# Reordered units and paced gathers in a cross-interaction kernel on one core

## The chip, the cores and the metric

The kernel runs on one core of one Trainium2 chip. The metric is device time in microseconds (us); lower is better. The core has a matmul engine (PE, with its weight loads shown apart as PEld), a vector engine (DVE), a scalar engine (ACT), a general engine that issues the gathers (POOL) and a queue engine that issues the other transfers (SP). Each runs its own list of instructions in order, and they meet through semaphores.

## What is computed

The reference is a recommendation model for 2048 samples: 16 embedding lookups, a cross interaction of these embeddings with 39 raw features, and three dense layers.

```python
e = jnp.stack([tbl_0[ids[:, 0]], ..., tbl_15[ids[:, 15]]], axis=1)      # 2048 x 16 x 16
A = jnp.repeat(x0, 16, axis=1)                                          # x0: 2048 x 39 x 16
Bm = jnp.repeat(e, 39, axis=2).reshape(b, 16 * 39, 16)
z = jnp.einsum('bnh,bnd,nk,khd,kd->bkh', A, Bm, alpha, w, hv[..., 0])
h = jnp.concatenate([z.reshape(b, 256), dense_ctx], axis=1)             # 272 wide
h = jnp.maximum(h @ W_top1 + b_top1, 0.0)                               # 512
h = jnp.maximum(h @ W_top2 + b_top2, 0.0)                               # 256
y = h @ W_top3
```

The tables have 1000, 1250, 12500 or 125000 rows of 16 numbers.

## The kernel before, in words

The batch is cut into eight halves of 256 samples (`NH = 8`), and the 39 features into five units of eight (`UH = 5`), so the loop has 40 steps (`STEPS`). Step s is unit s % 5 of half s // 5.

**Embeddings come in two ways.** Nine small tables (`HOT`) are held on chip in three bf16 parts each; PE picks their rows by a product with a one-hot plane (`pick_rows`, line 714), DVE makes the planes by comparing ids (`make_plane`, line 415) and sums the three parts into `e` (`keep_rows`, line 426). The other seven fields, and field 12 (`LATE`) in the first two halves, are gathered by POOL with indirect DMAs, one for each field and 128 samples (line 398). `GATHERED[n][j]` lists the fields of half n in three groups j; POOL waits for the ids and then issues all 116 gathers one behind the other. Each group has a semaphore of its own.

**The interaction.** ACT spreads `e` into windows (`spread_e`, line 552; it waits for `rows_kept` and for the groups of gathers up to its own). PE turns the windows into a PSUM bank (`turn_windows`, line 744), DVE multiplies them with a tile of `x0` (`multiply`, line 490), and PE contracts the product with prepared weights (`contract`, line 756) into `z_bank`. One fill of a bank serves two units (a pair) or the single one: the units go 0 and 1, 2 and 3, then 4 (`FILL_UNITS`). SP reloads the five x0 tiles, each after the products that read its predecessor.

**The dense layers.** Jobs named l1, l2 and l3 (`fill_t`, lines 677 to 698) run on PE one half behind the interaction, with ACT as the way out of PSUM (`empty`).

**The setup** before step 0: PE broadcasts ids (line 670), picks the rows of the first pack of tables (ten planes), works out the third parts of the second pack (`rest_sums`, lines 725 and 727), turns the first windows, makes 120 small matmuls for the weights (`sum_ab`, line 765), picks the second pack and makes the weights (line 778).

**The order of the work is written out by hand** in each engine's loop: `PLANES`, `KEEPS`, `JOBS` and `CONTRACTS` say what stands at which step, and the loop says in which order it stands there. A wait holds back all that is queued behind it on the same engine. The loop of PE, around which the change turns, is, shortened:

```python
if g in (1, 3):
    turn_windows(n, FILL_OF[g + 1])
elif g == 4 and n + 1 < NH:
    turn_windows(n + 1, 0)
# then l3 jobs, contract(...), picks if g in (1, 3), the other jobs, picks otherwise
```

`IDLE_TURNS` puts some transposes without use ahead of the first turns (line 736).

## Time and profile before

| | us |
|---|---|
| median of three runs | 342.14 (341.48 to 343.11) |
| the profiled execution | 341.91 |
| its span, first to last instruction | 340.1 |
| PE busy | 186.9 (55%) |
| DVE busy | 152.1 (45%) |
| POOL busy | 111.3 (33%) |
| ACT busy | 74.5 (22%) |

The numbers hereafter are us from the start of that span. Lines such as L714 are lines of the kernel before. In the timeline and waits, what stands behind an arrow is what ended the idle time; "issue" means that the profile shows nothing that the engine waited for. The busy share is a mean over very unlike stretches: the span is best read stretch by stretch.

### The profile page before, as it was taken

The page shows a single profiled execution, that of the slowest core. Times are in us where ns is not written, and L with a number is a line of the kernel's source. Part 1 is how long each engine was busy: PE and PEld are TensorE (multiplying, and loading weights), DVE is VectorE, ACT ScalarE, POOL GpSimd, SP SyncE. Part 2 cuts the span into 40 slices and gives each one's busy share as a digit, 9 for nine tenths or more (in the row PEclk, how much of TensorE's full clock was granted, in tenths as well). Part 3 has the DMA queues.
Part 4 walks back from the last instruction along what each step waited for, and adds up shares of the span by engine and source line. Part 5 has one row for each costly group of instructions (what it writes and reads, how often), then busy time and mean ns, then how long its engine had stood idle before and what let it go on. Part 6 is the DMA issues. An engine that isn't in the chain of part 4 may idle for free.

```text
span 340.1 us, 6034 instructions
## 1 busy us (share of the span) xinstructions
PE 186.9 (55%) x2626; PEld 136.6 (40%) x2626; DVE 152.1 (45%) x179; ACT 74.5 (22%) x201; POOL 111.3 (33%) x120
## 2 busy tenths in 40 slices
PE   5413000000000120001498899999999999999996
PEld 2311000000000010000386587787777777786664
DVE  5500000000000303100008989999999999978520
ACT  4300000000000100000152632534353523232222
POOL 4777777777777777750000000000000000000000
PEclk9555555555555555555599799999999999999999
DMA  5796910000000000500000327656665655640000
GB/s 104 300 226 195 253 27 7 6 7 7 7 7 6 7 9 7 129 6 0 0 2 4 138 113 194 251 140 203 197 203 184 175 230 126 251 123 2 2 0 0
DMA packets 14699, 32.70 MB, mean 96 GB/s; under 512 B 6620, under 2 KB 10569, under 8 KB 11593
## 3 DMA queue, kind: packets, MB, share of 16 engines
q1 hardware_dynamic: 9579, 31.04, 30.0%
q0 software_dynamic: 3712, 0.96, 3.0%
q10 hardware_dynamic: 1382, 0.34, 0.5%
q8 instruction: 20, 0.33, 0.4%
q14 instruction: 6, 0.04, 0.0%
HBM read 32.28 MB, written 0.05 MB: 95 GB/s over the span
## 4 chain that ended last, share of the span: by engine, by line
PE 50%; issue 43%; ACT 5%; ACTq 1%; DVE 0%
PE bank L714 11%; PE bank L756 10%; PE bank L684 9%; PE bank L690 7%; PE bank L744 3%; PE bank L677 3%; PE bank L765 2%; ACT ids_b L523 2%; PE bank L736 1%; ACT tower L529 1%; PE bank L778 1%; PE bank L698 1%; PE bank L670 1%; PE bank L725 1%; ACT parts L578 1%
## 5 line engine op out<-in xcount | busy, mean ns | idle before, releaser
L398 POOL DMA_INDIRECT e<-tbl_dram,ids_all x116 | 111.1, 957 | 38.6 <-issue 35.1
L490 DVE TENSOR_TENSOR prod<-x,bank 128x2048 f32<-128x2048 f32 x40 | 91.0, 2283 | 28.4 <-remote 17.0
L426 DVE TENSOR_REDUCE e<-bank 128x32 f32<-128x96 f32 (+2 forms) x30 | 9.7, 384 | 133.0 <-remote 97.6
L744 PE MATMUL bank<-consts,e_cols 128*128 128x128 f32 x80 | 15.2, 307 | 80.1 <-issue 80.1
L415 DVE TENSOR_SCALAR onehot<-ids_b 125x2304 bf16<-125x2304 f16 (+3 forms) x88 | 50.5, 624 | 7.7 <-ACT ids_b L523 5.6
L714 PE MATMUL bank<-parts,onehot 125*128 125x48 bf16 x1240 | 40.7, 186 | 14.7 <-issue 12.5
L714 PEld LDWEIGHTS bank<-parts,onehot 125*128 125x128 bf16 x1240 | 38.1, 98 | 20.5 <-issue 12.8
L744 PEld LDWEIGHTS bank<-consts,e_cols 128*128 128x128 f32 x80 | 11.1, 196 | 81.8 <-issue 81.6
L552 ACT COPY e_cols<-e 128x128 f32<-128x128 f32 x80 | 18.6, 303 | 106.7 <-issue 101.9
L756 PE MATMUL bank<-prod,m_w 128*32 128x256 f32 x640 | 39.0, 384 | 0.0
L690 PE MATMUL bank<-tower,w 128*128 128x256 f32 x128 | 32.2, 386 | 0.5
L684 PE MATMUL bank<-tower,w_z 128*128 128x256 f32 x128 | 31.5, 390 | 0.0
L765 PE MATMUL bank<-prod,alpha_p 128*32 128x128 bf16 x120 | 8.4, 303 | 38.0 <-issue 38.0
L690 PEld LDWEIGHTS bank<-tower,w 128*128 128x128 f32 x128 | 23.2, 190 | 6.6 <-ACT tower L529 3.7
L684 PEld LDWEIGHTS bank<-tower,w_z 128*128 128x128 f32 x128 | 23.1, 190 | 5.6 <-ACT tower L582 2.3
L756 PEld LDWEIGHTS bank<-prod,m_w 128*32 128x32 f32 x640 | 19.1, 111 | 13.1 <-issue 2.8
L765 PEld LDWEIGHTS bank<-prod,alpha_p 128*32 128x32 bf16 x120 | 4.6, 135 | 42.0 <-issue 42.0
L529 ACT ACTIVATE tower<-bank,b_w 128x256 f32<-128x256 f32 x32 | 13.4, 471 | 36.3 <-PE bank L684 36.3
L531 ACT ACTIVATE tower<-bank,b_w 128x256 f32<-128x256 f32 x16 | 7.6, 475 | 30.3 <-PE bank L690 30.3
L523 ACT ACTIVATE ids_b<-bank,row_of 125x512 f16<-125x512 f32 (+1 forms) x20 | 11.4, 622 | 10.2 <-PE bank L670 9.3
L567 ACT COPY tower<-bank 128x128 f32<-128x128 f32 x10 | 1.9, 286 | 45.9 <-PE bank L765 45.9
L559 ACT ACTIVATE ids_b<-ids_b,row_of 125x1024 f16<-125x1024 f16 (+1 forms) x8 | 9.6, 1247 | 4.0 <-DMA ids_b<-ids_half_dram 4.0
(50 smaller groups left out, 79.5 us busy)
## 6 DMA issues: line engine op xcount, KB each, us to landing
x<-x_dram SPq DMA_DIRECT2D x16, 1024.0 KB
x<-x_dram SPq DMA_DIRECT2D x16, 512.0 KB
ids_b<-ids_half_dram SPq DMA_DIRECT2D x4, 576.0 KB, 7.4
e<-tbl_dram,ids_all POOLq DMA_INDIRECT x116
prod<-windows_c_dram SPq DMA_DIRECT2D x1, 768.0 KB
prod<-windows_c_dram SPq DMA_DIRECT2D x1, 512.0 KB
w_z<-w_z_dram SPq DMA_DIRECT2D x1, 512.0 KB
w<-w_dram SPq DMA_DIRECT2D x1, 512.0 KB
```

What stands on the lines that cost most here:

```text
L398: nc.gpsimd.indirect_dma_start(out=e[:, tile, f * D:(f + 1) * D], out_offset=None, in_=t[f"tbl_{f}"][:, :], in_offset=bass.IndirectOffsetO ...
L415: nc.vector.tensor_scalar(onehot[:, at % NPLANE, lo:hi, :], ids_b[0:TP, n % 2, lo:hi, :], float(k), None, ALU.is_equal).then_inc(hot_made, 1)
L490: nc.vector.tensor_tensor(prod[:, s % NPROD, :].rearrange("p (q b) -> p q b", q=HP), x0[:, tile % NX, :].rearrange("p (q b) -> p q b", q=H ...
L523: made = nc.scalar.activation(ids_b[0:TP, n % 2, cols[0]:cols[-1] + 1, :].rearrange("p f b -> p (f b)"), src[0:TP, (cols[0] - m) * HB:(col ...
L529: made = nc.scalar.activation(h1[:, block, :], src[:, i * HB:(i + 1) * HB], ACT.Relu, bias=b1[:, block:block + 1])
L552: made = nc.scalar.copy(dst, src)
L684: made = nc.tensor.matmul(out[:, i * HB:(i + 1) * HB], w1_z[:, a, w], z_t[:, n % 2, a, :], start=False, stop=a == 1, skip_group_check=True)
L690: made = nc.tensor.matmul(out[:, 0:HB], w2[:, k, m * P:(m + 1) * P], h1[:, k, :], start=k == 0, stop=k == 3)
L714: made = nc.tensor.matmul(out, onehot[:, PLANE_AT[n, lo, k] % NPLANE, j, bt * P:(bt + 1) * P], parts[:, KT_AT[f] + k, :, :], start=k == 0 ...
L744: made = nc.tensor.transpose(win_bank[j][:, i * HB + bt * P:i * HB + (bt + 1) * P], src, ident)
L756: made = nc.tensor.matmul(z_bank[q * ZW:(q + 1) * ZW, a * HB:(a + 1) * HB], m_w[:, g, hp * ZW:(hp + 1) * ZW], prod[:, s % NPROD, hp * HB:( ...
L765: made = nc.tensor.matmul(ab_bank[ft][q * 2 * K:(q + 1) * 2 * K, ab_at[ft]:ab_at[ft] + P], alpha_p[:, ft, part, (1 - odd) * K:(3 - odd) * ...
```

## The change

The units of a half go in the order 0, 1, 4, 2, 3 (`UNIT_OF`): the first fill is a pair, the second the single unit, the third a pair. x0 tiles, gather groups and window blocks follow: group 0 has fields 0 to 6, group 1 fields 13 to 15, group 2 fields 7 to 12. Field 12 is no longer late: all nine small tables are picked from half 0 on, in two packs (4, 1, 2, 5 and 12, 7, 10, 13, 15), while in the last half fields 13 and 15 are gathered. POOL's gathers of half n now wait for products: group 0 for product 5(n-1) - 1, group 1 for 5(n-1) + 1, group 2 for 5(n-1) + 2 (for half 1, group 0 has no wait). ACT spreads the pair (group 2) at step 1 of a half and the single unit at step 0. PE turns the single unit's window at step 0 behind the jobs and ahead of the picks, and the pair's at step 2; the turn for the single unit of half 0 stands at step 1, ahead of half 1's picks. Contractions of the last half are grouped as in the others. Cut to its core:

```diff
-HOT = [12, 1, 2, 5, 4, 7, 10, 13, 15]
-LATE, LATE_FROM = HOT[0], 2
+HOT = [4, 1, 2, 5, 12, 7, 10, 13, 15]
+N_LAST = 7
-PACKS = [HOT[1:1 + N_FIRST], HOT[1 + N_FIRST:], [LATE]]
+PACKS = [HOT[:N_FIRST], HOT[N_FIRST:]]
+def end_hot(n):
+    return N_LAST if n == NH - 1 else len(HOT)
...
-FILL_OF = [0, 0, 1, 1, 2]
-FILL_UNITS = [[0, 1], [2, 3], [4]]
+UNIT_OF = [0, 1, 4, 2, 3]
+FILL_OF = [0, 0, 1, 2, 2]
+FILL_STEPS = [[0, 1], [2], [3, 4]]
-TILE_LOADS = [1, 1, 2]
-TILE_ROWS = [32, 32, 16]
+TILE_LOADS = [1, 2, 1]
+TILE_ROWS = [32, 16, 32]
...
-GATHERED = [[[f for f in fs if f not in HOT[first_hot(n):]] for fs in ([0, 1, 2, 3, 4, 5, 6], [7, 8, 9, 10, 11, 12, 13], [14, 15])] for n in range(NH)]
+GATHERED = [[[f for f in fs if f not in HOT[:end_hot(n)]] for fs in ([0, 1, 2, 3, 4, 5, 6], [13, 14, 15], [7, 8, 9, 10, 11, 12])] for n in range(NH)]
...
-IDLE_TURNS = {(0, 1): 16, (0, 2): 4, (1, 0): 14}
-CONTRACTS = {1: [0, 1], 3: [2], 4: [3], 5: [4]}
-for _n in range(1, NH - 1):
+IDLE_TURNS = {(0, 1): 4, (0, 2): 16, (1, 0): 14}
+CONTRACTS = {2: [0, 1], 3: [2], 4: [3], 5: [4]}
+for _n in range(1, NH):
     CONTRACTS[UH * _n + 3] = [UH * _n, UH * _n + 1, UH * _n + 2]
     CONTRACTS[UH * _n + 5] = [UH * _n + 3, UH * _n + 4]
-for _s in range(UH * (NH - 1), STEPS):
-    CONTRACTS[_s + 1] = [_s]
+GATHERS_AFTER = [-1, 1, 2]
...
                 for j in range(3):
+                    if UH * (n - 1) + GATHERS_AFTER[j] > 0:
+                        pool.wait_ge(prod_made, UH * (n - 1) + GATHERS_AFTER[j])
                     for f in GATHERED[n][j]:
...
-                if g in (0, 2):
-                    spread_e(n, FILL_OF[g + 2])
+                if g in (0, 1):
+                    spread_e(n, g + 1)
...
-                if s == 1:
-                    for unit in CONTRACTS[1]:
+                if s == 2:
+                    for unit in CONTRACTS[2]:
                         contract(unit)
-                    for plane in PLANES[1][:FIRST_PICKS]:
+                    for plane in PLANES[1]:
                         pick_rows(*plane)
...
-                if g in (1, 3):
-                    turn_windows(n, FILL_OF[g + 1])
+                if s == 1 or g == 2:
+                    turn_windows(n, g)
                 elif g == 4 and n + 1 < NH:
                     turn_windows(n + 1, 0)
...
                 for job in JOBS.get(s, []):
                     if job[0] != "l3":
                         fill_t(job)
+                if g == 0 and n > 0:
+                    turn_windows(n, 1)
                 if g not in (1, 3):
                     for plane in planes:
                         pick_rows(*plane)
+            contract(CONTRACTS[STEPS][0])
             fill_t(JOBS[STEPS][0])
-            for unit in CONTRACTS[STEPS]:
-                contract(unit)
+            contract(CONTRACTS[STEPS][1])
```

## Rows read from the trace of the kernel before

**Rows 1.** The page's 40 slices of 8.5 us: busy tenths.

```profile
PE   5413000000000120001498899999999999999996
...
POOL 4777777777777777750000000000000000000000
```

**Rows 2.** Busy time by engine in single stretches (a half is 229.38 to 248.29).

```profile
core 0: us, PE busy (x) PEld busy (x) DVE busy (x) ACT busy (x) POOL busy (x), PEclk, DMA share, GB/s
...
33.00:113.00 80.00, 0.62 (x2) 0.18 (x1) 0.00 (x0) 0.00 (x0) 60.49 (x65) 0.50 0.21 40
...
168.00:172.00 4.00, 4.00 (x117) 3.47 (x110) 0.00 (x0) 2.38 (x11) 0.00 (x0) 0.55 0.02 4
...
229.38:248.29 18.91, 18.84 (x313) 14.60 (x310) 18.26 (x20) 7.83 (x20) 0.00 (x0) 1.00 0.65 201
...
322.00:340.10 18.10, 14.71 (x132) 10.14 (x130) 2.29 (x1) 4.59 (x11) 0.00 (x0) 0.97 0.00 0
```

**Rows 3.** Waits: who waited for whom, us in total, times, longest.

```profile
DVE e L426 <- remote: 97.6, 1, 97.6
...
PE bank L744 <- issue: 80.1, 1, 80.1
```

**Rows 4.** PE's timeline, 10 to 35 us: start, us, instruction, count, idle before.

```profile
10.85 2.44 PE L714 MATMUL bank<-parts,onehot 125*128 125x48 bf16 x51 [1.86 <-ACT parts L578]
...
28.23 0.20 PE L714 MATMUL bank<-parts,onehot 125*128 125x48 bf16 x1 [1.87 <-issue]
28.94 1.20 PE L725 MATMUL bank<-table,consts 125*125 125x512 f32 x1 [0.51 <-issue]
32.02 1.01 PE L725 MATMUL bank<-table,consts 125*125 125x512 f32 x1 [1.88 <-issue]
34.13 0.59 PE L727 MATMUL bank<-parts,neg_ident 125*125 125x512 bf16 x1 [1.09 <-issue]
```

**Rows 5.** PE's timeline, 113 to 186 us.

```profile
114.80 1.13 PE L744 MATMUL bank<-consts,e_cols 128*128 128x128 f32 x4 [80.09 <-issue]
...
145.43 0.27 PE L765 MATMUL bank<-prod,alpha_p 128*32 128x128 bf16 x1 [2.53 <-issue]
...
167.12 0.27 PE L765 MATMUL bank<-prod,alpha_p 128*32 128x128 bf16 x1 [1.11 <-issue]
167.83 2.21 PE L765 MATMUL bank<-prod,alpha_p 128*32 128x128 bf16 x74 [0.44 <-issue]
...
170.59 2.15 PE L714 MATMUL bank<-parts,onehot 125*128 125x48 bf16 x64
...
184.96 0.64 PE L744 MATMUL bank<-consts,e_cols 128*128 128x128 f32 x4
```

**Rows 6.** POOL's timeline: first, twentieth and last of 116 gathers.

```profile
4.00 1.52 POOL L398 DMA_INDIRECT e<-tbl_dram,ids_all  x1 [3.56 <-DMA ids_all<-ids_dram]
...
28.94 0.95 POOL L398 DMA_INDIRECT e<-tbl_dram,ids_all  x1 [0.30 <-issue]
...
149.18 0.95 POOL L398 DMA_INDIRECT e<-tbl_dram,ids_all  x1 [0.31 <-issue]
```

**Rows 7.** SP's timeline, two of its transfers.

```profile
31.99 0.70 SPq L348 DMA_DIRECT2D ctx_x<-w_ctx_dram  x1
...
34.10 0.69 SPq L373 DMA_DIRECT2D w<-w_dram  x1
```

**Rows 8.** DVE's timeline, 113 to 186 us.

```profile
113.72 2.15 DVE L415 TENSOR_SCALAR onehot<-ids_b 125x1024 bf16<-125x1024 f16 x6
132.91 4.49 DVE L490 TENSOR_TENSOR prod<-x,bank 128x2048 f32<-128x2048 f32 x2 [17.05 <-remote]
...
185.70 2.29 DVE L490 TENSOR_TENSOR prod<-x,bank 128x2048 f32<-128x2048 f32 x1 [1.25 <-issue]
```

**Rows 9.** The page's costliest groups: busy us, mean ns of one, idle before.

```profile
L490 DVE TENSOR_TENSOR prod<-x,bank 128x2048 f32<-128x2048 f32 x40 | 91.0, 2283 | 28.4 <-remote 17.0 <-issue 8.0 <-PE bank L744 3.3
```

More of the change, by code:

```diff
@@ L93 @@
 EC = max(window_start(f) for f in range(8 * FT)) + CW
+assert max(window_start(f) for f in range(16)) + CW <= 7 * D and min(window_start(f) for f in range(32, F)) >= 13 * D
 AT_IDENT, AT_H_MASK, AT_K_MASK, AT_ROW = 0, P, 3 * P, 3 * P + K
@@ L119 @@
 PLANES_BY = {n: max(at for at, plane in enumerate(ALL_PLANES) if plane[0] == n) + 1 for n in range(NH)}
-FIRST_PLANES = sum(lo == 1 for n, lo, hi, k in ALL_PLANES if n == 0)
+FIRST_PLANES = sum(n == 0 and lo < N_FIRST for n, lo, hi, k in ALL_PLANES)
 def kept_at(n, p):
@@ L130 @@
 PE_IDS = 4
-JOBS = {BEFORE: [("ids", n, j) for n in range(2) for j in range(1, len(HOT), 2)]}
+JOBS = {BEFORE: [("ids", n, j) for n in range(2) for j in range(0, len(HOT), 2)]}
 for _n in range(2, PE_IDS):
@@ L420, in keep_rows @@
                 for p in packs:
-                    for first, places, fields, apart in SUM_RUNS[p]:
-                        if SUMS[p][first] == LATE and n < LATE_FROM:
-                            continue
+                    for first, places, fields, apart in (SUM_RUNS if n < NH - 1 else LAST_RUNS)[p]:
                         src = bass.AP(o_bank[p], first * D, [[512, P], [3 * SUM_W, 2], [fields * D, places], [1, fields * D], [SUM_W, 3]])
@@ L543, in spread_e @@
                     act.wait_ge(win_turned, fill_at(n - 2, j) + 1)
-                if n == 0 and j == 2:
+                if n == 0 and j == 1:
                     act.wait_ge(padded, 1)
-                for ft in range(2 * j, min(2 * j + 2, FT)):
+                for ft in FILL_BLOCKS[j]:
                     base, inner = WINDOWS[ft]
@@ L575, in keep_part @@
                 else:
-                    act.wait_ge([first_left, table_rest, late_left][p], n)
-                left = table[:, at:at + PACK_K[p], :] if n == 0 else [first_rest[n - 1], table_left, late_rest[:, n - 1]][p]
-                nc.scalar.copy(parts[:, at:at + PACK_K[p], n, :], left).then_inc(table_split, 1)
+                    act.wait_ge([first_left, table_rest][p], n)
+                for ks, left in [(ks, table[:, ks, :])] if n == 0 else [(ks, first_rest[n - 1])] if p == 0 else TABLES_LEFT:
+                    made = nc.scalar.copy(parts[:, ks, n, :], left)
+                made.then_inc(table_split, 1)
             def keep_z(n):
@@ L724, in rest_sums @@
                     pe.wait_ge(neg_made, 1)
-                    nc.tensor.matmul(table_left, ident[0:TP, 0:TP], table[:, ks, :], start=True, stop=False, skip_group_check=True)
+                    for ks, left in TABLES_LEFT:
+                        nc.tensor.matmul(left, ident[0:TP, 0:TP], table[:, ks, :], start=True, stop=False, skip_group_check=True)
                 pe.wait_ge(table_split, 3 + n + 1)
-                nc.tensor.matmul(table_left, neg_ident[:], parts[:, ks, n, :], start=False, stop=True, skip_group_check=True).then_inc(table_rest, 1)
+                for ks, left in TABLES_LEFT:
+                    made = nc.tensor.matmul(left, neg_ident[:], parts[:, ks, n, :], start=False, stop=True, skip_group_check=True)
+                made.then_inc(table_rest, 1)
             def turn_windows(n, j):
@@ L823, in _ @@
                         contract(unit)
-                if g in (1, 3):
-                    turn_windows(n, FILL_OF[g + 1])
+                if s == 1 or g == 2:
+                    turn_windows(n, g)
                 elif g == 4 and n + 1 < NH:
                     turn_windows(n + 1, 0)
-                planes = PLANES.get(s - 1, [])[FIRST_PICKS if s == 2 else 0:] if s > 1 else []
+                planes = PLANES.get(s - 1, []) if s > 2 else []
+                units = CONTRACTS.get(s, []) if s not in (0, 2, 4) else []
+                if s == UH * (NH - 1):
+                    contract(units[0])
+                    units = units[1:]
                 for job in JOBS.get(s, []):
@@ L832, in _ @@
                         fill_t(job)
-                if s > 1 and s != 4:
-                    for unit in CONTRACTS.get(s, []):
-                        contract(unit)
+                for unit in units:
+                    contract(unit)
                 if g in (1, 3):
```

113 lines of the change are left out of this document (54 added, 59 removed).

## The prediction, made before the changed kernel ran

> **What bounds the kernel now.** I read four views in this order. The digits of 40 slices first [rows 1]: PE works in the first slices, does next to nothing from slice 5 to slice 19, and is full from slice 20 on; POOL is at 7 tenths through exactly the empty stretch. Half of the execution is thus not matmul work at all. The stretches by engine say the same in numbers [rows 2]: from 33 to 113 us PE is busy 0.62 of 80 us, while a whole half-chunk of the steady loop (229.38 to 248.29) keeps it busy 18.84 of 18.91 us. So there are two regimes: a dead stretch up to about 168, and behind it a loop in which PE sets the pace and every us that PE loses is lost.
>
> The waits [rows 3] name who stands still in the dead stretch: DVE 97.6 us before its first row sum, PE 80.1 us before its first window turn. That row sum waits for the ten planes of picks of the first pack. PE's records show all 76 pick pairs as begun by 28.4 [rows 4], yet the sum starts at 113.2: a PE record tells when an instruction was taken in, and its completion lags. PE is therefore not waiting for data; it is crawling. How slowly is seen at the other end of the stretch [rows 5]: single matmuls come 2.80 us apart (the one at 145.43: 2.53 idle and 0.27 work), then 1.38 apart (the one at 167.12), four and two times 0.70. SP, a different engine, keeps the same beat (31.99 to 34.10 is 3 x 0.70) [rows 7]. Then at 167.83 the next 74 matmuls come in 2.21 us. Whatever holds PE lets go at once.
>
> What runs exactly then is the gathers [rows 6]: 116 of them, one each 1.25 us (0.95 work, 0.30 idle), from 4.0 to 150.1, with no wait between them. Two beats for each gather would be 1.40 us, and 116 x 1.40 = 162.4 us, which from about 5.0 (inside the first gather) ends at 167.4: between the last slow and the first fast record (167.12 and 167.83). The lag at the end fits too: the excess of 1.40 over 1.25, times 116, is 17.4 us behind the last gather's end. I take as the model: **each gather takes two beats of 0.70 us of something shared, and PE crawls as long as gathers are outstanding there.** Nothing in the trace names the thing shared. The timed runs (341.48 to 343.11) agree with the profiled execution (341.91), so the stretch is in all of them. That is why the second half of the change, the hold, decides, and the reordering is small.
>
> **The change part by part.** I sum against the profiled execution, 341.91: span 340.10 and 1.81 around it; the median of the runs, 342.14, is 0.23 above.
>
> *The hold, at the start.* POOL now issues the 14 gathers of half 0 and six of half 1, 20 in all, the last from about 28.9 [rows 6], and then waits for the first product. 20 x 1.40 = 28.0, so the crawl ends near 33.0 in place of 167.4. What PE has left there: at 2.8 us a pair, the 80 us up to 113.2 stand for some 29 pick pairs; at full pace 29 x 2.44/51 = 1.4 us [rows 4]. Then the rest sums, 1.20 + 1.01 + 0.59 = 2.8 [rows 4], with 160 more columns beside 512 (the second pack now holds five fields) 3.7; the first turn 1.13; the second rest sum 0.9 with the same columns; 120 sums at 2.21/74 each, 3.6; one id job 0.55 (170.04 to 170.59); 84 pick pairs (64 before) at 2.15/64, 2.8 [rows 5]. Together 14.1: the second pack's picks end at 33.0 + 14.1 = 47.1, where they ended at 172.7 before. Behind that point before had 340.1 - 172.7 = 167.4 us.
>
> *The hold, first release.* The first product ends near 41.5 (first turn at 39.2, product 2.28 [rows 9]) and lets two gathers go, the second product six more: 8 x 1.40 = 11.2 us in which PE crawls. Not at once: at the start of before PE took 51 pairs at full pace (10.85 to 13.29) although some six gathers had been issued [rows 4]. I give each burst that much free work: here 51 x 0.03 = 1.5, so 9.7 us are lost.
>
> *The hold, in the loop.* For halves 2 to 7 a burst of six goes out one product before the half ahead begins, two (six in the last half) two products later, six more one product after that. The last two bursts run into each other, since the product between needs nothing new of PE. So per half 6 x 1.40 = 8.4 and 8 x 1.40 = 11.2 us. The free work is 51 pairs at the loop's 313 in 18.91 [rows 2], 3.1 us. Lost: 5.3 + 8.1 = 13.4 a half, six times 80.4, and 5.6 for the four more gathers of the last half: 86.0. Bounds: nothing at all if bursts so short are swallowed, and 134.4 (96 x 1.40, first release included) if PE gets no free work. I take the value with the free work, as it is the only row that shows PE beside a fresh run of gathers.
>
> *The clock.* Behind the crawl PE runs at a granted 0.55 from 168 to 172 [rows 2], the lower level for some 3.6 of 4 us. Four turns took 1.13 us at 0.50 and 0.64 at 1.00 [rows 5], so 3.6 us there lose 1.6. If every one of 13 stalls costs that, 20; if none, 0. I take 10.
>
> *The order of the units, and the places of spread, turn and picks.* In before the third product starts at 185.70 [rows 8], behind a turn that stands after 96 pick pairs; that turn now comes first. But PE is busy nearly throughout this stage, so only its gaps can be won: 1 us. The last stretch has 18.10 - 14.71 = 3.4 us in which PE is free [rows 2], most of it the chain of layers 1 to 3 that no order removes; the last fill is now a pair and its turn stands earlier: 1 us. In the loop 0.07 us a half is free: nothing. Together -2, between -5 and +1.
>
> *Edits at nothing.* Field 12 is picked in the first two halves (+40 pairs), fields 13 and 15 gathered in the last (-32), at some 30 ns each: +0.2. The gathers stay 116. The splits of the late table go from DVE and ACT where PE sets the pace; if PE did not, they would give back some 1.5 us. The new wait on POOL holds only later gathers, as POOL does nothing else; ACT's spread waits for those, DVE and PE for the spread. A burst of six takes 7.5 us to issue and is due four products later (15.1 us at 18.91/5): that cover is gone only if a product takes under half its present time. SP's reloads of x0 follow the new steps with the same bytes.
>
> *A rule against the change.* The hold puts gathers beside products and planes, which until now ran after them. Where they did meet, two products took 4.49 us and six planes 2.15 [rows 8], against 2.283 a product on the whole [rows 9]: no slowing, so I add nothing. The Trainium skill (GPSIMD Engine Reference, section Specifications) says that POOL's SBUF interface is shared with VectorE and that two-port modes or two SBUF inputs contend. By that rule planes would slow beside each gather and the sum would grow; these rows don't show it.
>
> **Sum.** 47.1 + 9.7 + 167.4 + 86.0 + 10 - 2 + 1.8 = 320.0, forecast **320**.
>
> **The rivals.** *Bursts are swallowed* (chance 0.20). The crawl of before came under a stream without a pause, and got deep only after some ten gathers (by 28.23 PE takes single pairs 1.87 us apart [rows 4]); a burst of six to eight with a pause behind it may never get there. Then 47.1 + 167.4 - 2 + 1.8 = 214. Against it: the thinning starts at 13.3, about when the seventh gather goes out, and the three bursts of a half nearly touch. The Trainium skill (NOTIFIC — the notification-queue block, section Constraints, capacities, measured rates) puts some 500 trace records into that block before it pushes back on engines; if the beat is of that block, this rival is what its figure gives, and no row can show the block.
>
> *One beat a gather* (0.07): unqueued gathers cost 0.70. First release 5.6 - 1.5 = 4.1; a half (4.2 - 3.1) + (5.6 - 3.1) = 3.6, six times 21.6, and 2.8: 214 + 28.5 = 242.
>
> *The dead time only moves, and grows: slower* (0.16). Work and crawl overlapped hardly at all in before: 5 + 162.4 + 172.7 = 340.1. If a burst that meets a busy PE leaves it no free work, the loop pays all 134.4, with the clock 20: 47.1 + 167.4 + 134.4 + 20 - 2 + 1.8 = 369. Its place is the loop, its price the 3.1 us of free work in each of 13 bursts and the second half of the clock. It decides where the free work falls under 1.4 us a burst: 13 x 1.7 = 22 more than my sum is 342. Just there, within half a percent of before, lies 0.05.
>
> *The hold does nothing* would need gathers that are not the cause: the crawl would then stay at the start and 340 come out again; the match of 167.4 speaks against it, and it is within those 0.05.
>
> **How the numbers follow.** The forecast (285 to 338) has 0.52; 214 has 0.20, 242 0.07, no change 0.05, slower 0.16. Faster by over 0.5%: 0.79; within 0.5%, about what a measurement of this kernel can tell from no change: 0.05; slower: 0.16. The range must reach down to 214 and up to where the stalls take all free work without the clock, 349: 210 to 352.
>
> **What would show it.** Right: POOL's records in groups of 20, 8, then 6 and 8; the 120 sums in one piece near 40 us; in the loop PE gaps of 5 to 8 us behind each group, ended by "issue", in steps of 0.70, and a half of some 32 us. Wrong: halves of 18.9 us with gathers inside them (the first rival), gaps with a granted clock of 1.00 throughout (no clock term), or a crawl that outlasts 33 us although POOL is still.

## The result, and the profile after

The changed kernel takes **296.4 us** (median of 10 runs, 288.3 to 299.7) against 342.1 before; ratio 0.847, 95% interval 0.842 to 0.851. The forecast was 320, in a range of 210 to 352: the right side, but a fall of 46 us where 22 were forecast. The executions of the changed kernel spread over 11 us and the ratio goes by the fastest of them; the profiled one, read below, took 294.65 (span 292.7 and 1.95 around it), and what is said of single terms is said of it.

The 40 slices of the page of the changed kernel, and its costliest groups:

```profile
PE   6417497796977593997859494896759794699995
...
POOL 4774437007366455034642546025550737300000
...
L409 POOL DMA_INDIRECT e<-tbl_dram,ids_all x116 | 116.7, 1006 | 135.4 <-DVE prod L498 96.0
L498 DVE TENSOR_TENSOR prod<-x,bank 128x2048 f32<-128x2048 f32 x40 | 91.2, 2283 | 72.9 <-issue 36.4
```

Against [rows 1] there is no dead stretch any more: PE works from the first slice on, but it is nowhere full for long, and POOL works in portions up to slice 35. The products cost 2283 ns on average, as before [rows 9]; before them DVE now sits idle for 73 us in all, where it was 28.4.

The stretches of the changed kernel (us; then busy time of each engine and number of instructions, granted clock, DMA share, GB/s). The cuts are the starts of the 1st, 6th, 11th and 31st product, that is of halves 0, 1, 2 and 6:

```profile
0.00:38.19 38.19, 19.79 (x246) 11.69 (x247) 13.66 (x39) 12.62 (x35) 20.27 (x24) 0.96 0.79 206
38.19:74.82 36.63, 30.07 (x381) 22.43 (x378) 22.07 (x26) 12.25 (x33) 13.72 (x14) 0.76 0.45 123
74.82:102.05 27.23, 20.11 (x323) 15.73 (x322) 21.27 (x23) 8.39 (x21) 15.29 (x14) 0.91 0.49 151
102.05:235.29 133.24, 102.76 (x1247) 74.82 (x1247) 72.87 (x72) 28.72 (x81) 56.28 (x56) 0.84 0.37 112
235.29:292.70 57.41, 47.80 (x458) 31.64 (x454) 24.32 (x15) 14.15 (x42) 11.32 (x12) 0.87 0.08 23
```

Four whole halves now take 133.24 us, 33.3 each, where one took 18.9 [rows 2]. The loop is slower by three quarters; what is won is the dead stretch alone.

POOL in the changed kernel (start, us, instruction, idle before and what ended it):

```profile
25.64 0.94 POOL L409 DMA_INDIRECT e<-tbl_dram,ids_all  x1 [3.78 <-DMA ids_all<-ids_dram]
...
32.27 0.94 POOL L409 DMA_INDIRECT e<-tbl_dram,ids_all  x1 [0.30 <-issue]
40.74 0.94 POOL L409 DMA_INDIRECT e<-tbl_dram,ids_all  x1 [7.53 <-DVE prod L498]
...
49.48 1.09 POOL L409 DMA_INDIRECT e<-tbl_dram,ids_all  x1 [0.30 <-issue]
65.82 0.94 POOL L409 DMA_INDIRECT e<-tbl_dram,ids_all  x1 [15.25 <-DVE prod L498]
```

The first 14 gathers end at 21.85, the last of them started at 20.91. Then POOL waits 3.78 us for the ids of the later halves, issues six more, and only then comes the hold: two and six behind the first two products, the next six behind the fourth. PE beside them:

```profile
23.74 0.20 PE L718 MATMUL bank<-parts,onehot 125*128 125x48 bf16 x1 [0.46 <-issue]
24.41 0.96 PE L718 MATMUL bank<-parts,onehot 125*128 125x48 bf16 x20 [0.47 <-issue]
...
37.43 3.54 PE L718 MATMUL bank<-parts,onehot 125*128 125x48 bf16 x84
...
96.01 0.27 PE L718 MATMUL bank<-parts,onehot 125*128 125x48 bf16 x4 [0.47 <-issue]
96.77 0.30 PE L718 MATMUL bank<-parts,onehot 125*128 125x48 bf16 x5 [0.49 <-issue]
...
99.20 0.36 PE L718 MATMUL bank<-parts,onehot 125*128 125x48 bf16 x5 [1.11 <-issue]
```

At 24.41 PE is let go: 14 gathers at 1.40 us from 5.0 would be 24.6. Behind the fast start steps near 0.70 us are back, ended by "issue", four or five picks at a time (96.01 to 96.77 is 0.76, and 1.11 idle stands before 99.20). So each burst does stall PE, as forecast; what it costs where is the question.

### The profile page after: what moved, and what is told of

The parts are those of the page before. It is cut to its first block, busy times and chain, and to the rows that moved or that the text cites. A ratio compares the mean times of both kernels' runs of the same rounds, so it can differ in the third digit from the quotient of the medians.

```text
span 292.7 us, 6069 instructions
## 1 busy us (share of the span) xinstructions
PE 220.5 (75%) x2640; PEld 156.3 (53%) x2640; DVE 154.2 (53%) x173; ACT 76.1 (26%) x212; POOL 116.9 (40%) x120
## 3 DMA queue, kind: packets, MB, share of 16 engines
q0 software_dynamic: 3712, 0.96, 3.4%
## 4 chain that ended last, share of the span: by engine, by line
PE 62%; issue 15%; another core or an unknown queue 15%; ACT 5%; DMA 1%; ACTq 0%; DVE 0%
PE bank L718 14%; PE bank L763 12%; PE bank L690 12%; PE bank L696 11%; PE bank L751 4%; PE bank L676 3%; PE bank L683 2%; PE bank L742 1%; ACT tower L535 1%; PE bank L772 1%; PE bank L785 1%; PE bank L729 1%; DMA id<-consts_dram 1%; ACT m_w L596 1%
## 5 line engine op out<-in xcount | busy, mean ns | idle before, releaser
L409 POOL DMA_INDIRECT e<-tbl_dram,ids_all x116 | 116.7, 1006 | 135.4 <-DVE prod L498 96.0
L498 DVE TENSOR_TENSOR prod<-x,bank 128x2048 f32<-128x2048 f32 x40 | 91.2, 2283 | 72.9 <-issue 36.4
L718 PE MATMUL bank<-parts,onehot 125*128 125x48 bf16 x1248 | 50.0, 193 | 33.5 <-issue 33.2
L426 DVE TENSOR_SCALAR onehot<-ids_b 125x2304 bf16<-125x2304 f16 (+5 forms) x90 | 51.9, 624 | 26.3 <-PE bank L718 10.7
L690 PE MATMUL bank<-tower,w_z 128*128 128x256 f32 x128 | 40.0, 465 | 13.4 <-ACT tower L591 10.8
L763 PE MATMUL bank<-prod,m_w 128*32 128x256 f32 x640 | 47.2, 410 | 1.5 <-issue 0.6
L696 PE MATMUL bank<-tower,w 128*128 128x256 f32 x128 | 38.5, 447 | 5.5 <-ACT tower L535 3.7
L690 PEld LDWEIGHTS bank<-tower,w_z 128*128 128x128 f32 x128 | 27.8, 229 | 21.1 <-ACT tower L591 12.9
L696 PEld LDWEIGHTS bank<-tower,w 128*128 128x128 f32 x128 | 27.7, 229 | 12.3 <-ACT tower L535 5.3
L763 PEld LDWEIGHTS bank<-prod,m_w 128*32 128x32 f32 x640 | 20.6, 116 | 20.9 <-issue 12.4
L535 ACT ACTIVATE tower<-bank,b_w 128x256 f32<-128x256 f32 x32 | 13.4, 470 | 60.4 <-PE bank L690 41.1
L435 DVE TENSOR_REDUCE e<-bank 128x128 f32<-128x384 f32 (+3 forms) x24 | 9.4, 443 | 20.1 <-remote 11.6
L751 PE MATMUL bank<-consts,e_cols 128*128 128x128 f32 x80 | 17.6, 335 | 1.5 <-ACT e_cols L558 1.0
L529 ACT ACTIVATE ids_b<-bank,row_of 125x256 f16<-125x256 f32 (+1 forms) x28 | 13.3, 531 | 16.3 <-PE bank L676 15.3
L751 PEld LDWEIGHTS bank<-consts,e_cols 128*128 128x128 f32 x80 | 13.4, 204 | 6.8 <-issue 4.6
L676 PE MATMUL bank<-ids_half,pick 9*125 9x256 f16 x36 | 9.1, 367 | 7.9 <-issue 4.5
L676 PEld LDWEIGHTS bank<-ids_half,pick 9*125 9x125 f16 x36 | 4.7, 168 | 12.2 <-issue 7.1
L591 ACT COPY tower<-bank 128x512 f32<-128x512 f32 x8 | 4.7, 585 | 20.8 <-remote 15.0
L566 ACT ACTIVATE ids_b<-ids_b,row_of 125x1024 f16<-125x1024 f16 (+2 forms) x12 | 9.9, 890 | 0.0
```

The lines of the kernel that those rows point to most:

```text
L409: nc.gpsimd.indirect_dma_start(out=e[:, tile, f * D:(f + 1) * D], out_offset=None, in_=t[f"tbl_{f}"][:, :], in_offset=bass.IndirectOffsetO ...
L426: nc.vector.tensor_scalar(onehot[:, at % NPLANE, lo:hi, :], ids_b[0:TP, n % 2, lo:hi, :], float(k), None, ALU.is_equal).then_inc(hot_made, 1)
L498: nc.vector.tensor_tensor(prod[:, s % NPROD, :].rearrange("p (q b) -> p q b", q=HP), x0[:, tile % NX, :].rearrange("p (q b) -> p q b", q=H ...
L529: made = nc.scalar.activation(ids_b[0:TP, n % 2, cols[0]:cols[-1] + 1, :].rearrange("p f b -> p (f b)"), src[0:TP, (cols[0] - m) * HB:(col ...
L535: made = nc.scalar.activation(h1[:, block, :], src[:, i * HB:(i + 1) * HB], ACT.Relu, bias=b1[:, block:block + 1])
L676: made = nc.tensor.matmul(out[0:TP, (f - m) * HB:(f - m + 1) * HB], pick[:, f:f + 1].to_broadcast([len(HOT), TP]), ids_half[:, n * HB:(n + ...
```

## The experiments

Differences between products are starts of L498 (or its like) on DVE. A kernel's time is the median of its runs. The edits are cut to their core.

### Which half of the change counts

**The hold alone**, in the kernel before:

```diff
                 for j in range(3):
+                    if UH * (n - 1) + (-1, 1, 2)[j] > 0:
+                        pool.wait_ge(prod_made, UH * (n - 1) + (-1, 1, 2)[j])
```

> The kernel before with the hold alone: its own unit order and gather groups, and POOL waiting for products 5(n-1)-1, 5(n-1)+1 and 5(n-1)+2 ahead of the groups of half n. Theory of the prediction (the crawl is the gathers' doing, the hold decides): the whole step from 342 to 296 comes from here, so 294 to 302 us, PE full speed by about 25 to 37 us. Rival (the unit order and the earlier turns carry a good part): above 315 us.

Measured 304.95 us, ratio 0.892 (0.889 to 0.895). With the old groups its bursts are of 6, 6 and 2 gathers, not 6, 2 and 6. **The order alone**: the same two lines taken out of the changed kernel.

> The changed kernel without the waits on POOL. Theory of the prediction: 116 gathers in one stream again, the crawl lasts to about 167 us, time 336 to 344 us. Rival (order carries): below 325 us.

Measured 342.86 us, ratio 1.001 (0.998 to 1.004). The crawl is back in full; its slices:

```profile
PE   6437211000000000100389899999999999999996
```

Behind the crawl, though, a half is quicker than in [rows 2]; one of them by engine:

```profile
242.35:260.45 18.10, 18.10 (x300) 14.38 (x296) 18.10 (x19) 7.88 (x21) 0.00 (x0) 1.00 0.62 208
```

PE needs 18.10 us for it where it was 18.91, and DVE has no idle time in it. In turn the first product starts only at 168.79 us, behind the crawl, where before had done two products inside it at 132.91 [rows 8].

So the hold is what changes the time. Yet with the hold the order is worth 8.6 us, not 2. Is it the place of the turn?

```diff
                     for plane in PLANES[1]:
                         pick_rows(*plane)
+                    turn_windows(0, 1)
-                if s == 1 or g == 2:
+                if g == 2:
```

> The changed kernel with one of its moves undone: the turn of the single unit of half 0 stands behind the 90 pick pairs of half 1 again, as in the kernel before. The prediction gave the moves of the order 1 us at the start. If the turn's place is what makes the changed kernel faster than the hold alone (296.4 against 305.0), this lands at 302 to 308 us; if the early turn is covered anyway, 294 to 298 us.

Measured 293.74 us: the turn's place gives nothing. Or the four gathers of field 12 that the change moves from the first halves to the last? In the hold alone these are left out, and the field set to zero:

```diff
-GATHERED = [[[f for f in fs if f not in HOT[first_hot(n):]] ...
+GATHERED = [[[f for f in fs if f not in HOT] ...
```

> The kernel before with the hold, and without the four gathers of field 12 in halves 0 and 1 (that field is zero there: left out). It asks where the 8.6 us between the hold alone (305.0) and the whole change (296.4) come from. Theory A (the four early gathers, which the change moves to the last half: 4 x 1.40 us or more on the path of the start): 293 to 300 us. Theory B (order of units, spreads and packs): 303 to 306 us.

Measured 303.0 us (299.7 to 306.7), 2 less than the hold alone by the medians, 3 to 5 by its two shorter executions: part of the 8.6 at most, and how much is unclear. What tells more are the two orders with no gather in the way, which two of the runs below give (plain transfers in the old order, no later gathers in the new one); all columns are of one profiled execution each. Us by products, and what the gathers add in each order:

| from, to | old order, none | hold alone | added | new order, none | changed | added |
|---|---|---|---|---|---|---|
| 1st to 6th product | 36.2 | 46.8 | 10.6 | 34.7 | 36.6 | 1.9 |
| 6th to 11th | 20.9 | 34.1 | 13.2 | 20.8 | 27.2 | 6.4 |
| 11th to 31st | 75.3 | 128.3 | 53.0 | 71.4 | 133.2 | 61.8 |
| 31st to the end | 46.4 | 54.7 | 8.3 | 45.2 | 57.4 | 12.2 |
| sum | 178.8 | 263.9 | 85.1 | 172.1 | 254.4 | 82.3 |

The spans of the two held kernels differ by 10.1 us (302.8 and 292.7): 6.7 are the new order itself, most of it 0.8 to 1 us in each half; 2.8 are the gathers, which cost the new order less at the start and more in the loop; the rest lies ahead of the first product. With the order alone the 6.7 are lost again, as more of the setup is left behind the crawl.

### What a gather takes, and who pays

**Half the rows** of each gather, in the kernel before:

```diff
-  out=e[:, tile, f * D:(f + 1) * D], ... ids_all[:, tile, f:f + 1]
+  out=e[0:64, tile, f * D:(f + 1) * D], ... ids_all[0:64, tile, f:f + 1]
```

> The kernel before, gathers unheld, each gather of 64 rows in place of 128 (the other 64 samples get zeros there, set once by DVE in its idle time: half of the gathered rows are left out). Theory A (what is shared is taken by the row): a gather takes 0.70 us of it, under the 1.25 us that POOL needs to issue one, so there is no backlog; PE is free well ahead of 100 us and the time falls below 260 us. Theory B (by the gather, however many rows it has): crawl to about 167 us as before, 338 to 346 us.

Measured 341.82 us, ratio 0.998 (0.995 to 1.001): theory B. The trace is sharper than the time. Its last gather and PE at the end of the crawl:

```profile
143.58 0.90 POOL L398 DMA_INDIRECT e<-tbl_dram,ids_all  x1 [0.30 <-issue]
144.79 0.91 POOL L398 DMA_INDIRECT e<-tbl_dram,ids_all  x1 [0.30 <-issue]
```

```profile
167.49 2.11 PE L767 MATMUL bank<-prod,alpha_p 128*32 128x128 bf16 x71 [1.11 <-issue]
```

Two stretches of [rows 2] in the same run:

```profile
33.00:113.00 80.00, 1.28 (x5) 0.88 (x5) 2.57 (x7) 1.50 (x5) 59.87 (x67) 1.00 0.18 35
168.00:172.00 4.00, 4.00 (x110) 3.47 (x101) 0.00 (x0) 2.15 (x11) 0.00 (x0) 1.00 0.02 4
```

POOL is faster here (1.21 us a gather in place of 1.25) and done at 145.70 instead of 150.13 [rows 6], and the crawl still ends at 167.49 (167.83 before [rows 5]). 116 x 1.40 from 5.0 is 167.4 in both: the 1.40 us go by the gather, neither by POOL's pace nor by rows. The clock says something too: here it was granted in full (1.00, of the two levels of 1.2 and 2.4 GHz the upper), also in the 4 us behind the crawl, and the third product starts at 185.63, against 185.70 with 0.50 and 0.55 [rows 2, 8]. The lower clock is not what makes the crawl, and cost nothing there. The timed runs of the kernel before agree: a mean granted clock of 0.752 (341.41 us) or 0.995 (341.65).

**Plain transfers** of the same size, from the same queue, in place of the lookups (kernel before):

```diff
-  nc.gpsimd.indirect_dma_start(out=e[:, tile, f * D:(f + 1) * D], ...)
+  nc.gpsimd.dma_start(e[:, tile, f * D:(f + 1) * D], t[f"tbl_{f}"][0:P, :])
```

> The kernel before with each of POOL's 116 gathers replaced by a plain transfer from the same queue of the first 128 rows of the same table (the lookup of the gathered fields is left out). Theory A (any transfer that POOL issues takes two beats of 0.70 us): crawl to about 167 us, 335 to 345 us. Theory B (the lookup itself is what is shared): no crawl, PE in full from about 20 us, 190 to 215 us.

Measured **197.26 us**: no crawl. POOL's timeline, and the line of its queue on the page (packets, MB, share of 16 engines), of this run and of that with half the rows:

```profile
23.44 57.98 POOL L398 DMA_DIRECT2D e<-tbl_dram  x100 [10.07 <-DMA ids_all<-ids_dram]
```

```profile
q0 software_dynamic: 3712, 0.96, 4.2%
```

```profile
q0 software_dynamic: 3712, 0.48, 2.0%
```

These come out every 0.58 us (57.98 us for 100), twice as fast as the gathers, and leave the same number of packets in the same queue, without holding PE. So it is not POOL's transfers, their packets or their landing; it is the indirect instruction itself. What it occupies for 1.40 us no row of these traces names, and it stays open; so does whether the recording of the instructions has a part in it, which the prediction raised with its first rival.

**No gathers behind half 0** in the changed kernel (their fields zero, the waits for them taken out):

```diff
-            for n in range(NH):
+            for n in range(1):
```

> The changed kernel with the gathers of halves 1 to 7 left out (their fields are zeros); what is left are the 14 of half 0. Both theories: no stall behind 25 us, halves of 18.1 us, so 38.2 to the first product as in the changed kernel and 172.1 from there to the end as with the order alone: 212 us, 205 to 218. A second cause of stalls in the loop (the waits of the new order, x0 transfers) would show as more than 220 us.

Measured 204.6 us (203.0 to 212.7; the profile is of one of 211.6), halves of 18.1. From the first product to the end the profile has 172.2 us, the same as with the order alone (340.9 - 168.79 = 172.1). So the later gathers are what makes the loop of the changed kernel slow: 102 of them add 82 us (table above), 0.8 each.

### Bursts, or a spacing

**Portions of three**, in place of 6, 2, 6:

```diff
-  if UH * (n - 1) + GATHERS_AFTER[j] > 0: pool.wait_ge(prod_made, UH * (n - 1) + GATHERS_AFTER[j])
+  due = UH * (n - 1) + (GATHERS_AFTER[j] if n < 2 else 5 * at // count - 2)   # for each gather
```

> The changed kernel with the 14 gathers of a half (from half 2 on) let go in portions of 3, 3, 3, 3, 2, one portion a product from product 5(n-1)-2 to 5(n-1)+2, in place of 6, 2, 6; same gathers, same last release. Theory of the prediction (a burst has 3.1 us of free work, then costs 1.40 us a gather): 3 x 1.40 - 3.1 = 1.1 us a product, 5.5 a half in place of 13.4, so about 48 us less: 245 to 255 us. Rival (no free work that a pause buys back: every gather costs PE the same wherever it stands): 290 to 300 us as before.

Measured 274.2 us (271.1 to 280.3): 22 us won where 48 were expected, between the two theories. From the 11th to the 31st product it is 30.0 us a half. **Each gather by itself**, behind the products and planes of DVE in turn:

```diff
+  pool.wait_ge(*marks[at * len(marks) // count])   # marks: 5 products, some 10 planes a half
```

> The changed kernel with each gather from half 2 on let go by itself: 14 (18 in the last half) spread evenly over the marks that DVE leaves in five steps (each product, each plane behind it). Bursts theory, with the free work now read from two loops (mean half from the tenth product to the thirtieth 33.3 us with bursts of 6 and 8, 30.0 us with five of 3, against 18.1 us with no gather beside it): one gather at a time costs less than its 1.40 us of free work, so halves fall to 18 to 21 us and the time to 225 to 245 us. Rival (a budget: what is shared is spent by the gather wherever it stands, and PE has only what is left of it): halves stay at 28 to 31 us, 265 to 280 us.

Measured 294.2 us, outside the ranges of both theories: the edit did not space the gathers. DVE leaves its marks in a bunch, so POOL again issues in a row: the 14 gathers from 123.06 to 144.06 stand 1.25 to 1.8 us apart but for one gap of 4.4, then none goes out for 11.6 us. A wait for the other engines' progress hardly paces them.

So POOL was given a **pause of its own** instead: no wait for products, and behind each gather from half 1 on one, two or four memsets of a scratch tile.

```diff
-  if UH * (n - 1) + GATHERS_AFTER[j] > 0: ...
+  for _ in range(2 if n > 0 else 0):
+      if pauses > 0: pool.wait_ge(idled, pauses)
+      nc.gpsimd.memset(idle[:], 0.0).then_inc(idled, 1)
+      pauses += 1
```

> The changed kernel without the waits for products; in their place POOL sets a scratch tile (128 x 240, estimated 0.21 us by 0.87 ns an element of its 3.12 us memset) once behind each gather from half 1 on, so that the stream has no bursts but a wider spacing: 1.25 to 1.55 us. Backlog theory (what is shared takes 1.40 us a gather and PE crawls only while gathers queue there): near the edge, so the time falls anywhere from 340 (under 1.40) to 230 (over it). Rival (PE is held for as long as gathers stream, at any spacing): the stretch lasts to some 24 + 102 x 1.25 to 1.55 = 150 to 180 us and the time is 320 to 355 us.

> The same with two memsets behind each gather: spacing 1.5 to 1.9 us, over the 1.40. Backlog theory: no queue can build up, PE keeps its pace, halves of 18 to 22 us, 212 to 240 us in all (the last gather near 24 + 102 x 1.7 = 197 us, just in time for the last half). Rival (held as long as gathers stream): 330 to 370 us.

> The same with four memsets: spacing 1.9 to 2.5 us. Backlog theory: PE keeps its pace, but POOL is now the bound: 14 gathers a half take 27 to 35 us, the last lands at 24 + 102 x 2.2 = 250 us, and some 30 us follow: 255 to 310 us with PE stalls ended by data, not by issue. Rival (held as long as gathers stream): above 340 us.

Measured 318.2, **256.3** and 328.8 us; the last two lie above the ranges of the backlog theory (to 240 and to 310) and below those of the rival. With one memset: the slices, POOL's step, and PE at the end of the crawl:

```profile
PE   6418222322247045476323899999999999999996
...
POOL 4757888888888888888885000000000000000000
```

```profile
31.21 0.95 POOL L410 DMA_INDIRECT e<-tbl_dram,ids_all  x1 [0.16 <-issue]
...
32.65 0.95 POOL L410 DMA_INDIRECT e<-tbl_dram,ids_all  x1 [0.16 <-issue]
...
171.52 0.95 POOL L410 DMA_INDIRECT e<-tbl_dram,ids_all  x1 [0.16 <-issue]
```

```profile
173.57 0.20 PE L724 MATMUL bank<-parts,onehot 125*128 125x48 bf16 x1 [1.11 <-issue]
173.70 1.11 PE L682 MATMUL bank<-ids_half,pick 9*125 9x256 f16 x4
```

With two: the slices, POOL's step, the stretches from the 11th to the 21st and from there to the 36th product, and the longest wait:

```profile
PE   5423869799499999999999389956896739607995
```

```profile
32.06 0.95 POOL L410 DMA_INDIRECT e<-tbl_dram,ids_all  x1 [0.15 <-issue]
...
33.84 0.95 POOL L410 DMA_INDIRECT e<-tbl_dram,ids_all  x1 [0.15 <-issue]
```

```profile
95.49:132.95 37.46, 36.58 (x588) 29.16 (x581) 37.46 (x38) 15.70 (x41) 33.68 (x53) 1.00 0.64 200
132.95:210.51 77.56, 58.29 (x792) 45.24 (x789) 50.20 (x47) 18.60 (x57) 69.02 (x122) 0.90 0.42 121
```

```profile
ACT e_cols L564 <- DMA e<-tbl_dram,ids_all: 46.2, 9, 9.5
```

With a gather every 1.43 us PE is held to 173.57, and the last gather ends at 172.47: no backlog is left at the end. PE is not dead beside them, only slow: from 30 to 171 us it is busy 53.2 us with 465 matmuls, where a half of the loop has 313 in 18.9. With one every 1.78 us PE is busy 36.58 of 37.46 us beside the gathers. That would fit 1.40 us a gather plus a share for PE's own instructions; it is argued, not shown. With two memsets POOL becomes the limit: from 133 us on ACT's spreads wait for the data (42.5 of the 46.2 us), and with four (one gather in 2.5 us) that is all: halves of 37 us.

### Towards a faster kernel

**One and two memsets in turn** (1.43 and 1.78):

> The changed kernel without the waits for products, with one and two memsets behind the gathers in turn from half 1 on: between the runs with one (1.43 us a gather while DVE is still, crawl) and with two (1.78 us, none). Backlog theory with a budget (1.40 us a gather, and PE's own work takes what two memsets left at most, 0.38 of 1.78): at 1.6 us the queue grows while PE is at full pace and PE is slowed a little, to halves of 20 to 23 us, but the last gather is out 18 us earlier: 238 to 252 us against 256.3. If the edge is sharper than that and 1.6 lies below it: 290 us or more.

Measured 237.1 us (233.1 to 237.9). **The kernel before, with nothing but a pause** of two memsets of 128 x 176:

> The kernel before with nothing changed but a pause: two memsets of a 128 x 176 scratch tile behind each gather from half 1 on, spacing estimated 1.65 us, no wait for products, its own order. Backlog theory: the crawl ends with half 0's gathers, no stall by issue behind it, time 245 to 265 us. Rival (the units' order is needed for the gathers to hide): over 280 us.

Measured **235.3 us**, ratio 0.690 (0.687 to 0.693), with the old order of units and no wait for a product. It has the lowest median here with nothing left out; the run before it had one execution of 233.1, under all of this one's (234.3 to 236.6), so the two are not told apart. Its slices, half 4 by engine, and POOL's step:

```profile
PE   6442140077988799999999999999999999969994
```

```profile
144.93:163.83 18.90, 18.83 (x313) 14.59 (x309) 18.90 (x20) 7.83 (x20) 16.76 (x31) 1.00 0.66 205
```

```profile
26.81 0.95 POOL L401 DMA_INDIRECT e<-tbl_dram,ids_all  x1 [0.16 <-issue]
...
28.48 0.95 POOL L401 DMA_INDIRECT e<-tbl_dram,ids_all  x1 [0.16 <-issue]
```

18.83 us of PE in 18.90, with gathers all the way: the loop of [rows 2] within a hundredth, at a step of 1.67 where DVE is still.

**Fewer gathers** (the last half picks all nine tables, 112 in place of 116; SP loads the later ids ahead of its first wait), first with two memsets, then in turn, then with four short ones:

```diff
-N_LAST = 7
+N_LAST = 9
+            sp.dma_start(ids_all[:, 2:, :], ...)      # ahead of sp.wait_ge(gathered[0][0], ...)
```

> The changed kernel without the waits for products, two memsets behind each gather from half 1 on, the last half picks all nine tables (112 gathers in place of 116), and SP loads the later ids ahead of its first wait. POOL is the bound behind half 3 in the run with 116, so four gathers of some 2.0 us and about 3 us of waiting for the ids come off the end: 244 to 249 us. Rival (the 32 more pick pairs and the crawl without a break at the start take it back): 253 to 258 us.

> The version that the runs point to: one and two memsets in turn behind the gathers from half 1 on, 112 gathers, the later ids loaded ahead of SP's first wait, no wait for products. The mean spacing with one and two in turn was 1.79 us with DVE at work (from 27.0 to 209.6 us), so the last of 98 paced gathers ends at 22.8 + 98 x 1.79 = 198 us, 25 us follow as in the run with 116: 222 to 228 us. Against it: at 1.6 us a crawl may come up again in the setup, where DVE is still, as there is no pause for the ids any more: 235 to 250 us.

> The same with four memsets of 128 x 8 in place of one or two of 128 x 240: a pause that hardly touches SBUF beside DVE (the memsets of 240 grew from 0.32 to up to 0.54 us with DVE at work). Estimated spacing 1.45 to 1.75 us, and steadier. If the spacing beside a busy DVE stays above the 1.6 that held: 216 to 226 us, POOL no longer the bound; if it falls under about 1.5: a crawl as with one memset, 300 us or more.

Measured 245.0, 243.7 and 238.7 us. The first is 11 us better than with 116, the second 6.5 worse than its like, as its expectation feared; the third misses its 226. Loading the ids early takes away POOL's break in the setup, so that the crawl of the first gathers is not cut: the first product comes at 41.5, 51.1 and 50.5 us, at 37.4 and 36.8 in the likes of the first two, which have the break. The last run puts the break back (ids where the change has them), with four short memsets in half 1 and three behind it:

> 112 gathers, short memsets of 128 x 8 behind each: four in half 1, where DVE is still much of the time, three from half 2 on, where DVE's work stretches gathers and memsets by itself (mean spacing 1.92 us with four); the later ids are loaded where the changed kernel loads them, so that POOL's break of some 3.5 us stands in the setup again. First product near 37 us in place of 50.5, the last gather at 26 + 14 x 1.9 + 84 x 1.75 = 200 us, 25 us behind it: 222 to 230 us. If three (spacing some 1.55 us where DVE is still) bring the crawl back in the loop: halves over 22 us, 240 us or more. If the break does nothing: 235 to 240 us.

Measured 251.5 us (243.6 to 254.2). The first product is back at 39.5, so the break brings the first product forward by 4 to 14 us, depending on the pause behind the gathers (11 with four short memsets); but three short memsets (1.54 us a gather) are too few in the loop, in the profiled execution (251.76) 25.2 us a half from the 11th to the 31st product.

Step of the gathers where DVE is still, their mean step between the 11th and the 31st product, where DVE stretches it, and what PE does beside them:

| step, us | mean in the loop | kernel | PE |
|---|---|---|---|
| 1.21 and 1.25 | | half the rows; before | crawl to 167.5 and 167.8, 22 and 18 us past the last gather |
| 1.43 | | one memset | slow to 173.6, 1 us past it |
| 1.54 | 1.73 | the last run | 25.2 us a half |
| 1.43 and 1.78 in turn | 1.86 | alternate; the same with 112 gathers | 19.4 and 20.9 us a half |
| 1.67 | 1.88 | before with a pause | 19.0 us a half (18.8 without gathers) |
| 1.70 | 2.04 | four short | 18.3 us a half (17.9 without) |

So a step that PE bears is one of some 1.9 us in the loop, not of 1.67: the memsets were set by the step where DVE is still, and the loop added the rest.

## Why the prediction was right and wrong

**Right: what holds PE.** The gathers cause the crawl (without the later ones 204.6, with plain transfers 197.3), each for 1.40 us, and the hold decides while the order alone changes nothing (1.001). The end of the crawl by 116 x 1.40 held at two paces of POOL (1.25 and 1.21 us), that by 14 x 1.40 in the changed kernel. With the order alone, where the wait for the ids cuts the stream too, 25.19 + 102 x 1.40 is 168.0, and PE is let go at 168.33.

**Right in the sum, by luck: the four full halves.** With the clock's share of eight of 13 stalls the prediction had 4 x 13.4 + 6.2 = 59.8 us for them; the gathers added 61.8. But the parts are off against each other, as the clock cost more. One kind of matmul in the changed kernel, behind a stall and a little later, and its groups on the pages of the changed kernel and of the run with no later gathers:

```profile
117.04 3.78 PE L690 MATMUL bank<-tower,w_z 128*128 128x256 f32 x8 [4.62 <-ACT tower L591]
...
122.68 1.97 PE L690 MATMUL bank<-tower,w_z 128*128 128x256 f32 x8
```

```profile
L690 PE MATMUL bank<-tower,w_z 128*128 128x256 f32 x128 | 40.0, 465 | 13.4 <-ACT tower L591 10.8
```

```profile
L691 PE MATMUL bank<-tower,w_z 128*128 128x256 f32 x128 | 31.4, 389 | 0.0
```

The first eight run at a granted 0.50 (117.04 to 120.61) after 4.62 us without work, the next eight at 1.00 (122.68 to 124.50). In the four halves 64 matmuls of L690 take 528 ns on average and 391 without later gathers, 72 of L696 464 and 379, 40 of L751 341 and 288: 17.0 us in all, where 6.2 stood. That leaves 44.8 for stalls where 53.6 stood, and some of the 44.8 is work put off from half 1 (below).

**Wrong: "20 x 1.40 = 28.0, so the crawl ends near 33.0".** The 20 early gathers were priced as one stream. The wait for the ids cuts it behind the 14th, and PE is free at 24.41. The six behind the break do cut the 120 sums into six pieces (29.63 to 36.89; "in one piece near 40" missed too), but without them the last six sums start as late as 35.82, and the first product at 37.52 where it is 38.19: they cost 0.7 us. The second pack's picks end at 37.43 + 3.54 = 40.97 where 47.1 stood: **6.1 us**. The wait stood in the code; the trace of before could not show it, as its 16 gathers of half 0 last until the ids are there. In the last runs the break brings the first product forward by 4 to 14 us.

**Wrong: the first stalls, priced like those of a full half.** Up to the 6th product the sum had 9.7 + 5.3 = 15.0 us of stalls, and the gathers added 1.9; in half 1 it had 13.4 and they added 6.4. Together **20.1 us**. The prediction took PE to be "busy nearly throughout this stage". In the new order without later gathers it is not: from 41.00 to 72.23 it is busy 27.03 us, and the 4.2 us of gaps can take part of the bursts. They can't take all. The work beside the first burst is also of few and long matmuls: the 20 of L785 take 5.29 us from 40.80 on, with gathers beside them, and 5.12 without. And the clock takes nothing more there: it is granted at 0.76 with the gathers and at 0.75 without. Which of these counts most is not shown. Half 1 is full (20.66 of 20.79), and part of what it seems to save is put off: PE has 323 records in it, 392 without gathers, and in the four halves behind it 1247 in place of 1167. At the mean pace of each stretch without gathers (an estimate) that is 3.6 us missing in half 1 and 4.9 too much behind it. The end was near: 13.7 forecast, 12.2 added.

**Wrong: the order's -2.** From the first product on, the new order takes 172.1 us and the old one 178.8 with no gather beside them; "in the loop 0.07 us a half is free: nothing" missed the largest part of that. But the sum joined the rest of before at the last pick, behind which before had 167.4, two products being done by then. In the new order the first product starts 2.8 us ahead of the last pick (38.19 and 40.97), so 169.3 stand against the 167.4: **+1.9** in place of -2.

**Too small: the clock's 10 us.** The place where the term was read does not bear it out: with half of the rows the clock stayed at 1.00 behind the crawl, and no tenth of a us came of it. In the loop it does count, and the four halves alone lost the 17.0 us above.

In sum: 40.97 + 167.4 + 1.9 + 82.3 + 1.95 around the span = 294.5. Of the 25.4 us between 320.0 and 294.65, 6.1 are the start, 23.4 the stalls with the clock (95.7 + 10 forecast, 82.3 added), and the order takes 3.9 of it back. So the step that failed first is the price of a burst, taken as the same wherever it falls: stalls far too dear at the start and in half 1, the clock too cheap in the loop.

**The free work of 3.1 us a burst** is no fixed size. 33.3 us less 14 x 1.40 leaves 13.7, so 18.1 - 13.7 = 4.4 us of PE's half were done inside two bursts; without the clock's 4.3 a half it would be 8.7, some 4.3 a burst (an estimate from the rows above). With five portions it is 30.0 - 19.6 = 10.4, thus 7.7; the same three kinds of matmul lose 9.4 us in the four halves there, 2.3 each, which makes 10.0 in five, 2.0 a portion. Shorter bursts have less of it, and the clock still falls: with that, portions of three gave 22 us and not 48.

**The rivals.** Bursts being swallowed (214) would have needed a spacing, not a pause between bursts: the changed kernel has POOL idle for products for 96 us in all, and its halves are 33.3 us all the same. One beat a gather (242) does not fit the crawls that end by 1.40. The slower case (369) stayed out: a burst kept more free work than 1.4 us. That the hold does nothing is out by the hold alone (0.892).

**The rule on SBUF.** The prediction weighed that planes might slow beside a gather. They did not (125x2304 planes take 756 ns in the changed kernel and 753 before), nor did the products (2283 ns in both). POOL did: in the run with four short memsets a group of four takes 0.61 us alone and here 1.69 beside planes, a gather 0.95 and here 1.48 (timelines of POOL and DVE):

```profile
100.74 0.95 POOL L410 DMA_INDIRECT e<-tbl_dram,ids_all  x1
101.70 1.69 POOL L417 MEMSET idle<- 128x8 f32 x4
...
105.23 1.48 POOL L410 DMA_INDIRECT e<-tbl_dram,ids_all  x1
```

```profile
98.29 2.27 DVE L504 TENSOR_TENSOR prod<-x,bank 128x2048 f32<-128x2048 f32 x1
...
101.60 1.42 DVE L432 TENSOR_SCALAR onehot<-ids_b 125x2304 bf16<-125x2304 f16 x2
...
105.13 2.16 DVE L432 TENSOR_SCALAR onehot<-ids_b 125x2304 bf16<-125x2304 f16 x3
```

Beside the product at 98.29 a group of four keeps its 0.61 (at 99.99). The Trainium skill (GPSIMD Engine Reference, section Specifications) says that POOL's SBUF interfaces are shared with VectorE and contend with its two-port modes or two SBUF inputs. The trace agrees in that POOL loses beside planes and not beside products. The planes lose too, beside longer memsets: 831 ns with two of 128 x 176. Here that even helps: it widens the spacing of the gathers when DVE works.

## What to carry to other kernels

When a slow stretch runs at its own fixed beat beside another engine's stream, change the stream's pace before its place: one gather every 1.67 us in place of 1.25 was worth 106 us, holding them behind products 37, and it needed no new order. A price of a stall is no constant: ask at each place which work meets it, what gaps are there and what the clock does behind it, and check the parts, as a sum can come out right while they are off. And look for breaks that the code has but the trace of before could not show.

## What was not expected of the hardware

- An indirect gather holds something for 1.40 us however many rows it has (128 or 64: crawl to 167.8 and 167.5), while a plain transfer of POOL with as many packets (3712 in each queue) goes out every 0.58 us and holds nothing. What it is stays open.
- The way from a slow PE to a free one is short: a gather every 1.43 us leaves it 53 of 141 us, 1.54 (1.73 on the mean of the loop) halves of 25.2 us, 1.67 (1.88) 18.83 of 18.90 us.
- The granted clock was 0.50 in one crawl and 1.00 in another of the same length (80 us with 0.62 and 1.28 us of PE work): it tells neither the cause nor the cost of the crawl. In the loop of the changed kernel it does cost: eight matmuls take 3.78 us at 0.50 and 1.97 at 1.00.
- POOL's instructions stretch beside DVE's planes (a gather from 0.95 to 1.48 us) and not beside its products.
